# Attention's q stack in the place of the first stage's weight remainders, and wide products for scale and offset

**Profiler page.** How to read it: one execution, slowest core, us unless ns; L and a number is a source line. 1 busy time by engine, 2 the same in 40 slices (tenths; PEclk the granted TensorE clock), 3 DMA queues, 4 the chain that set the end, 5 groups by cost and what they waited for, 6 DMA issues and landing times. The chain is left out here.

```text
span 3591.9 us, 47122 instructions
## 1 busy us (share of the span) xinstructions
PE 3431.2 (96%) x16672; PEld 2241.0 (62%) x16672; DVE 2077.5 (58%) x3325; ACT 1514.0 (42%) x2789; POOL 2018.6 (56%) x1613
## 2 busy tenths in 40 slices
PE   7999899999999999999999959999999995999998
PEld 5777445545454545545455438888888883778876
DVE  5776677777777777777777435222222213354554
ACT  2332366666666666666666732111111112122121
POOL 3654388798878978888888812222222223343342
PEclk9999999999999999999999979999999997999999
DMA  4555686868778686877865543222222213222221
GB/s 173 182 172 203 119 152 118 156 134 143 145 139 156 121 156 133 142 144 140 155 123 106 120 139 88 79 68 74 71 71 62 69 36 132 86 87 77 72 87 42
DMA packets 176737, 419.32 MB, mean 117 GB/s; under 512 B 15382, under 2 KB 62998, under 8 KB 151670
## 3 DMA queue, kind: packets, MB, share of 16 engines
q1 hardware_dynamic: 153606, 249.59, 26.4%
q0 software_dynamic: 22896, 166.73, 24.0%
HBM read 162.25 MB, written 87.03 MB: 69 GB/s over the span
## 5 line engine op out<-in xcount | busy, mean ns | idle before, releaser
L845 DVE TENSOR_REDUCE part_max<-ps_att 128x1 f32<-128x512 f32 x1972 | 1226.8, 684 | 381.6 <-PE ps_att L763 381.5
L891 ACT ACTIVATE probs<-ps_att 128x512 f32<-128x512 f32 x2048 | 1063.6, 603 | 533.1 <-PE ps_att L735 469.8
L942 POOL TENSOR_TENSOR prob_sums<-prob_sums,probs 128x512 f32<-128x512 f32 x884 | 1142.9, 1536 | 55.2 <-DMA probs<-probs 55.2
L787 PE MATMUL ps_att<-probs,v_tok 128*32 128x512 f32 x4096 | 547.2, 606 | 0.0
L1433 POOL TENSOR_TENSOR ff_g_lo<-ff_g,ff_g_hi 128x512 fp32r<-128x512 f32 x128 | 165.6, 1294 | 548.2 <-DVE ff_g_hi L1394 548.2
L735 PE MATMUL ps_att<-q_stack,k_first 97*128 97x512 f32 x768 | 326.6, 425 | 6.1 <-ACT probs L891 5.8
L735 PE MATMUL ps_att<-q_stack,k_stack 97*128 97x512 f32 x768 | 321.0, 426 | 8.1 <-ACT probs L891 7.5
L1302 ACT ACTIVATE ff_g<-ps_ff 128x512 f32<-128x512 f32 x128 | 76.8, 600 | 578.5 <-PE ps_ff L1186 578.5
L763 PE MATMUL ps_att<-k_first,q_stack 96*128 96x512 f32 x756 | 302.5, 400 | 7.3 <-DMA q_stack<-qk 7.3
L763 PE MATMUL ps_att<-k_stack,q_stack 96*128 96x512 f32 x768 | 303.6, 395 | 0.0
L1923 POOL TENSOR_TENSOR av_gated_lo<-av_full,av_gated_hi 128x512 fp32r<-128x512 f32 x64 | 94.5, 1477 | 313.8 <-ACT av_gated_hi L1760 313.8
(11 more groups left out here) (205 smaller groups left out, 5528.0 us busy)
## 6 DMA issues: line engine op xcount, KB each, us to landing
probs<-probs POOLq DMA_DIRECT2D x159, 1024.0 KB, 8.6
q_stack<-qk SPq DMA_DIRECT2D x144, 128.0 KB, 7.0
qk<-rot_hi SPq DMA_DIRECT2D x64, 256.0 KB, 6.5
qk<-rot_lo SPq DMA_DIRECT2D x64, 256.0 KB, 2.5
av_gate_rows<-gate SPq DMA_DIRECT2D x64, 256.0 KB
k_stack<-qk SPq DMA_DIRECT2D x24, 512.0 KB, 10.7
k_first<-qk SPq DMA_DIRECT2D x18, 512.0 KB, 10.7
x_in_sb<-in_x SPq DMA_DIRECT2D x8, 1024.0 KB, 7.0
```

What stands on the lines that cost most here:

```text
L787: mm = nc.tensor.matmul(o_ps[rows, :], t["v"][:, steps[w]["b"], k, rows], t["p"][:, w % PR, h, :], start=(k == 0), stop=(k == LT - 1))
L845: nc.vector.tensor_reduce(t["pm"][:, r, k:k + 1], mx[mx_uses % 3], AX.X, ALU.max)\
L891: nc.scalar.activation(t["p"][:, at % PR, h, :], sT[(at * G + h) % 3], ACT.Exp)\
L942: nc.gpsimd.tensor_tensor(x, first, t["p"][:, w % PR, h, :], ALU.add).then_inc(s["acc_done"], 1)
```

**Old kernel.**

| | before |
|---|---|
| median of 3 runs | 3592.47 us |
| profiled execution, its own time | 3593.72 us |
| its span | 3591.9 us |
| TensorE (PE) busy | 3431.2 us, 96% |
| VectorE (DVE) busy | 2077.5 us, 58% |
| GpSimd (POOL) busy | 2018.6 us, 56% |
| ScalarE (ACT) busy | 1514.0 us, 42% |
| first stage / attention begins | 0 us / about 395.7 us |

**Computes.**

```python
scale = t_emb @ w_scale                  # 2 x 512, one row for each batch entry
offset = t_emb @ w_offset
h = layer_norm(x) * scale + offset
q = rotary(h @ wq / sqrt(512)); k = rotary(h @ wk); v = h @ wv
a = softmax(einsum('bhik,bhjk->bhij', q, k))
y = einsum('bhij,bhjv->bhiv', a, v)
...                                      # output projection, MLP, the second block
```

**Change tried.**

`qkv_lo` and `q_stack` become one tile, allocated around both stages. The first stage loads block 1 of q (a third of the stack) behind its last store of v; attention's own first q load and its wait are gone. Scale and offset: instead of 32 products with 128 x 128 weights and 2 columns, 8 products with 128 x 2 of `cond` as weights and 512 columns give rows, which VectorE copies out of PSUM and TensorE turns into columns with 8 transposes. In the first x block the copy to the high part moves from ScalarE to VectorE, and ScalarE does its four affines ahead of the weights.

```diff
--- before.py
+++ after.py
@@ -90,7 +90,7 @@
         def sb(name, shape, dt=F32):
             return ctx.enter_context(nc.sbuf_tensor(name, shape, dt))
 
-        wh, wl = sb("qkv_hi", [P, DC, 3 * D], F32R), sb("qkv_lo", [P, DC, 3 * D], F32R)
+        wh, wl = sb("qkv_hi", [P, DC, 3 * D], F32R), t["q"]
         tab = sb("rotary", [P, 2, L])
         cond, b1 = sb("cond", [P, DC, B]), sb("b1_in", [P, DC])
         x = sb("x_in_sb", [P, 2, TT, D])
@@ -106,13 +106,14 @@
         raw = vst[:].rearrange("p a g j n -> p a (g j n)").rearrange("p a (f n) -> p a f n", f=DC)
         op = x[:].rearrange("p a j f -> p (a j f)").rearrange("p (k n) -> p k n", k=DC)
         ff, q1 = hf, hl[:, 0, 0, :]
+        vrow = rot
         kept = vst[:, 0].rearrange("p g j n -> p (g j n)").rearrange("p (i n) -> p i n", i=4)
         pieces = [(i, slice(i * D, (i + 1) * D), slice(f, f + 2), float(D) ** -0.5 if i == 0 else 1.0)
                   for i in range(3) for f in (0, 2)]
-        s = phase(nc, ctx, "pre_cond_in pre_w_in pre_ident_set pre_mem_set pre_vec_done pre_vec_out pre_tab_in0 pre_tab_in1 "
+        s = phase(nc, ctx, "pre_cond_in pre_w_in pre_ident_set pre_mem_set pre_vec_rows pre_vec_kept pre_vec_done pre_vec_out pre_tab_in0 pre_tab_in1 "
                            "pre_wq_in0 pre_wq_in1 pre_w_hi pre_w_lo pre_x_in0 pre_x_in1 pre_stats pre_aggr pre_var pre_root "
                            "pre_rstd pre_xn pre_turned pre_full pre_hi pre_lo pre_mm pre_rot_ops pre_rot pre_rhi pre_rlo "
-                           "pre_v_out pre_b1_out pre_ones_set pre_head_in0 pre_head_in1 pre_head_in2 pre_head_in3 pre_q1_in "
+                           "pre_v_out pre_b1_out pre_ones_set pre_head_in0 pre_head_in1 pre_head_in2 pre_head_in3 pre_q1_in pre_q_in "
                            "pre_mx_free pre_neg_max pre_mt_out pre_max_set pre_op_in pre_b_in pre_wp_mm pre_wp_out "
                            "pre_wp_stored0 pre_wp_stored1 pre_wp_stored2 pre_wp_stored3 "
                            "pre_st_h0 pre_st_h1 pre_st_h2 pre_st_h3 pre_st_l0 pre_st_l1 pre_st_l2 pre_st_l3 "
@@ -208,6 +209,11 @@
                     sp.wait_ge(s["v_out"], TT * (n + 1))
                     sp.dma_start(a["v"][b, :, nn * TT * P:(nn + 1) * TT * P].rearrange("(g p) n -> p g n", p=P),
                                  vst[:, n % 2].rearrange("p g j n -> p g (j n)")).then_inc(s[f"st_v{n % 2}"], 16)
+                for part, hl_at in enumerate((0, 1, 0)):
+                    for half in range(2):
+                        src = a["qk"][0, 0, hl_at, half * 64:half * 64 + 64, TB:2 * TB].rearrange("(h i) t -> i h t", h=G)
+                        at = part * KD + half * HD
+                        sp.dma_start(t["q"][at:at + HD, :, 0:TB].bitcast(F32), src).then_inc(s["q_in"], 16)
                 for i in range(HC):
                     if i == HC // 2:
                         sp.wait_ge(s["mt_out"], 1)
@@ -223,11 +229,14 @@
                 for i in range(2):
                     sp.wait_ge(s[f"st_v{i}"], 16 * NA // 2)
                 sp.wait_ge(s["max_set"], 16 * G)
+                sp.wait_ge(s["q_in"], STACK)
 
             @block.tensor
             def _(pe):
                 def wait_bank(kind, number):
                     i = at_use[kind, number]
+                    if i == 4:
+                        pe.wait_ge(s["vec_kept"], 2)
                     if i == 5:
                         pe.wait_ge(s["vec_out"], 2)
                     if i >= 6:
@@ -277,6 +286,21 @@
                                                   w[:, f, 2 * D:3 * D],
                                                   start=(m == 0 and f == 0), stop=(m == 2 and f == DC - 1))
                     mm.then_inc(s["mm"], 1)
+
+                def modulation():
+
+
+                    for k in range(DC):
+                        for v, w in enumerate((wa, wb)):
+                            mm = nc.tensor.matmul(ps[32 * v:32 * v + B, 6, :], cond[:, k, :], w[:, k, :],
+                                                  start=(k == 0), stop=(k == DC - 1))
+                    mm.then_inc(s["vec_rows"], 1)
+                    pe.wait_ge(s["vec_kept"], 2)
+                    for v in range(2):
+                        for f in range(DC):
+                            at = (v * DC + f) * B
+                            mm = nc.tensor.transpose(ps[:, 7, at:at + B], vrow[0:B, v, f * P:(f + 1) * P], c["ident"][0:B, 0:B])
+                    mm.then_inc(s["vec_done"], 1)
 
                 def vectors(out, w, f):
                     for k in range(DC):
@@ -316,11 +340,7 @@
                 turn(0, 1)
                 pe.wait_ge(s["cond_in"], 16)
                 pe.wait_ge(s["w_in"], 32)
-                for v, w in enumerate((wa, wb)):
-                    for f in range(DC):
-                        at = (v * DC + f) * B
-                        mm = vectors(ps[:, 7, at:at + B], w, f)
-                mm.then_inc(s["vec_done"], 1)
+                modulation()
                 turn(0, 2)
                 turn(0, 3)
                 m = 0
@@ -408,6 +428,9 @@
 
                 stats(0)
                 normed(0)
+                dve.wait_ge(s["vec_rows"], 1)
+                for v in range(2):
+                    nc.vector.tensor_copy(vrow[0:B, v, :], ps[32 * v:32 * v + B, 6, :]).then_inc(s["vec_kept"], 1)
                 dve.wait_ge(s["vec_done"], 1)
                 n_vec = DC * B
                 nc.vector.tensor_copy(c["scale"][:], ps[:, 7, 0:n_vec]).then_inc(s["vec_out"], 1)
@@ -419,6 +442,9 @@
                                                    in1=wh[:, rows, cols].bitcast(F32), op0=ALU.mult, op1=ALU.subtract)\
                         .then_inc(s["w_lo"], 1)
 
+                for f in range(DC):
+                    dve.wait_ge(s["full"], f + 1)
+                    nc.vector.tensor_copy(hh[:, 0, f, :], hf[:, f, :]).then_inc(s["hi"], 1)
                 weight_lo(0)
                 weight_lo(1)
                 for f in range(DC):
@@ -472,6 +498,8 @@
                         act.wait_ge(s["lo"], u - DC + 1)
                     nc.scalar.activation(hf[:, f, :], ps[:, u % 2, :], ACT.Identity, bias=of_v[:, f, n // NB:n // NB + 1],
                                          scale=sc_v[:, f, n // NB:n // NB + 1]).then_inc(s["full"], 1)
+                    if n == 0:
+                        return
                     act.wait_ge(s["full"], u + 1)
                     if n >= 2:
                         wait_done(act, "v", (n - 1) * TT - 1)
@@ -501,13 +529,9 @@
                     nc.scalar.activation(wh[:, rows, cols], raw[:, i % 2, rows], ACT.Copy, scale=scale).then_inc(s["w_hi"], 1)
 
                 act.wait_ge(s["vec_out"], 2)
-                affine(0, 0)
-                affine(0, 1)
-                weight_hi(0)
-                weight_hi(1)
-                affine(0, 2)
-                affine(0, 3)
-                for u in range(2, len(pieces)):
+                for f in range(DC):
+                    affine(0, f)
+                for u in range(len(pieces)):
                     weight_hi(u)
                 root(1)
                 for n in range(NA):
@@ -659,7 +683,6 @@
                 sp.wait_ge(s["l_kept"], i + 1)
                 sp.dma_start(a["lS"][g * G:(g + 1) * G, cols], t["l"][0::KD, :]).then_inc(s["l_stored"], 16)
 
-            load_q(0, 0, 1, "q_first1")
             sp.dma_start(t["v"][:, 0].rearrange("p k n -> p (k n)"), a["v"][0, 0:P, :]).then_inc(s["v_first"], 16)
             load_q(0, 0, 2, "q_first2")
             for at, st in enumerate(steps):
@@ -748,8 +771,8 @@
                     pe.wait_ge(s[f"q_in{n}"], STACK * (unit + 1))
                 elif unit:
                     pe.wait_ge(s[f"q_in{n}"], STACK * unit)
-                else:
-                    pe.wait_ge(s[f"q_first{n}"], STACK)
+                elif n == 2:
+                    pe.wait_ge(s["q_first2"], STACK)
 
             def maxima(st, k):
 
@@ -963,11 +986,11 @@
             return ctx.enter_context(nc.sbuf_tensor(name, shape, dt))
 
         t = dict(
-            t, k1=sb("k_stack", [S3 + 1, G, L], F32R), q=sb("q_stack", [S3 + 1, G, L - TB], F32R),
+            t, k1=sb("k_stack", [S3 + 1, G, L], F32R),
             v=sb("v_tok", [P, B, LT, P]), p=sb("probs", [P, PR, G, TB]), acc=sb("prob_sums", [P, 2, G, TB]),
             o=sb("o_sb", [P, TB]), l=sb("l_sb", [P, TB]))
         ps = ctx.enter_context(nc.psum_tensor("ps_att", [P, 8, 512], F32))
-        names = ("q_in0 q_in1 q_in2 q_in3 q_first1 q_first2 v_first k_in v_in mx_full mx_free neg_max max_set0 max_set1 "
+        names = ("q_in0 q_in1 q_in2 q_in3 q_first2 v_first k_in v_in mx_full mx_free neg_max max_set0 max_set1 "
                  "score exp pv psum acc_done paired0 paired1 l_in recip rl_stored sum_done o_kept l_kept y_stored l_stored "
                  "ones_set")
         s = phase(nc, ctx, " ".join("at_" + n for n in names.split()))
@@ -1954,6 +1977,7 @@
```

(1 more changed line is left out.)

**Estimate beforehand.** TensorE, 96% busy, was taken as the bound, so only its idle time at opening and seam could be won. Seam 6.5 us plus opening 1.5 us made 8 us of 3592.5: 3584.5 us expected, between 3579 and 3592.

**After the run.** Run time stayed within half a per cent, down by 0.46%.

| | before | after |
|---|---|---|
| median of the runs timed together (6 each) | 3591.93 us | 3578.39 us |
| lowest to highest | 3590.37 to 3604.18 us | 3573.79 to 3595.27 us |
| ratio, 95% interval | | 0.9954 (0.9938 to 0.9970) |
| profiled execution, its own time / span | 3593.72 / 3591.9 us | 3573.79 / 3572.0 us |
| scale and offset ready, ScalarE's first affine | 29.47 us | 22.96 us |

The ratio says 16.5 us saved (3592 x 0.0046), 10.8 to 22.3 us by its interval, and the two medians lie 13.5 us apart; 8 us were forecast. The profiled execution after is the quickest of its six, so its 19.9 us are more than the typical saving.

The account below looks back on a forecast made before the run.

Parts of the forecast that it names:

- a gain ahead of its full stretch carries to the end: From 56 us on TensorE is full, so what the opening wins carries to the end.
- about 1.5 us remains: Opening: scale and offset ready 2 to 4 us earlier, 1.3 us given back, about 1.5 us left as net gain.
- scale and offset 2 to 4 us earlier: Opening: with wide products, copies and turns, scale and offset are ready 2 to 4 us earlier.
- 1.3 us for the new order of the first x block: Opening: four affines and VectorE's copies now precede the second weight remainder, which releases the second x load; 1.3 us lost.
- priced at 7 to 10 us: Opening: eight wide products, 0.85 us each at full speed, some cold, replace 64 narrow records taking 13.8 us.
- about as priced: Opening: two copies out of PSUM, 1.2 us, and eight turns, about 1 us, newly on the path.
- net 6.5 us: Seam between first stage and attention: the 7.35 us q wait goes, up to 2 us of value wait comes.
- The 7.35 us wait for q: Seam: attention's first maxima wait 7.35 us for q rows launched at 395.67; loading them within the first stage removes it.
- At most 2 us of new wait for the values: Seam: values land by about 402.5 to 404.6, TensorE asks near 402.6, so up to 2 us of wait.
- the prediction's 6.9 us: Attention's start: slow TensorE does 16 matmuls at 0.43 us, about 6.9 us, before asking for values.
- the lower bound, 402.5 us: Seam: early end of the forecast landing of the values, 402.5 to 404.6, their load starting near 395.7.
- The way in which it might have ended slower: Half-speed wide products (13.7 us) plus copies and turns, and value load stalling attention beyond 7 us won: about 3596 us.

**Why the prediction was too small: the opening, priced at 1.5 us, was worth about 7.**

The change saved 16.5 us by the timed ratio of 0.9954 (0.9938 to 0.9970; the medians are 13.5 us apart), and 8 us were forecast. The main cause of the saving is two separate gains, both ahead of the long stretch in which TensorE is full: the wide products start everything behind them about 7 us sooner, and the q block loaded within the first stage saves about 7 us by attention's second output. The first was mis-sized.

**TensorE is the bound, and a gain ahead of its full stretch carries to the end: right on the whole.** From attention's second output to its last the saving grew by just 1.9 us, from 17.96 to 19.86 us. That it stayed so even is in part luck. This stretch took 1559.5 us before and 1556.7 to 1566.2 us in the seven other traces; with the q stack and its load alone, a trace that was 6.5 us ahead at the second output had lost all of it by the last (2079.38 against 2079.21 us). The timed ratio, over six executions of each, is the firmer witness.

**The opening, "about 1.5 us remains": wrong, this is the step that failed.** The prediction had scale and offset 2 to 4 us earlier, took off 1.3 us for the new order of the first x block, and kept 1.5 us. Attention began at 395.67 us before and at 387.95 us after, 7.7 us sooner. With the change's opening alone (wide products and new order) it began at 388.96 us, with the wide products alone at 389.1 us, and with the old opening at 395.6 to 396.5 us. Two terms of that sum were off.

- The products were priced at 7 to 10 us, one after the other. They took 5.06 us, since scale's rows go to PSUM partitions 0 and 1 and offset's to 32 and 33: the diff puts the two sets in different columns of TensorE, and their records start within 0.01 us of each other. Writing both to partitions 0 and 1 (in two banks) made them take turns, 8.2 us, inside the range priced, and attention began 2.9 us later. The Trainium skill (TensorEngine Tiling (Array Packing), Key Properties) has it that "Tiles operate independently" and can multiply in parallel; the trace agrees. Copies (1.39 us) and turns (0.66 us) were about as priced. Scale and offset were ready 6.5 us sooner, not 2 to 4.
- The new order of ScalarE was charged 1.3 us. From the first affine to the second x load it took 6.72 us before and 6.99 us after, 0.3 us more; the wide products with the old order took 6.72 us too, and brought attention to nearly the same time (389.1 us). The prediction does not say how its 1.3 us came about.

So the second x load went out 6.2 us sooner (29.95 against 36.19 us). That block was turned 6.9 us sooner, since it also landed faster. The last 0.8 us, up to attention's 7.7, is within the 0.9 us by which attention's begin varies with the old opening.

**The seam, "net 6.5 us": near in size, but only in part by the predicted path.** The 7.35 us wait for q went. At most 2 us of new wait for the values was foreseen; TensorE asked for them 6.7 us after attention's begin, as the prediction's 6.9 us had it, but they landed after 9.6 us where 8.9 was the most foreseen (no row gave the lower bound, 402.5 us). The wait was 3.06 us, and TensorE ran slow again behind it: the second value product came 5.6 us after the first instead of 3.1. So the changed kernel's first output came only 1.7 us sooner after attention's begin (63.7 against 65.4 us); its other 8.5 us came in the second block.

With the q stack and its load alone there was no such wait, and the start went about as forecast, 7.6 us sooner by the second value product; 4.2 us of that were left at the first output and 6.5 us at the second. That this meets the forecast to the digit is luck. In three traces with attention's loads as before the second output came 121.9 to 124.1 us after its begin, in three with the new one 113.8 to 117.6 us, 7 us between the means; at the first output the means are 3.2 us apart. With the other two q loads put off as well, the values landed in 6.3 us, and the wait and the slow stretch behind it were gone.

**Not foreseen: the stop in attention's second block.** The trace before has 3.8 us of idle TensorE near 475 us and slow products behind it (granted clock 0.50 from 478 to 486 us). The transfers that sum pairs of probabilities took up to 17.2 us beside the q loads; GpSimd, which adds the sums, fell behind, ScalarE waited 3.89 us for it, and TensorE for ScalarE.

With only the fourth q block loaded later, the kernel before took 3591.15 us against 3597.39 us, and the stop fell to 0.5 us. The trace of the changed kernel has none, and so shows 10.2 us for the seam instead of 6.5. That is luck in part. With the q stack and its load alone 3.8 us of such waits were there, and 2.2 us with the changed kernel's own loads and the products in the same columns. In seven of the eight traces the block is long (55.7 to 58.7 us) where GpSimd's first addition came 29.7 us or more after attention's begin, and short (50.1 to 52.8 us) where it came by 27.9 us. The eighth, with two q loads put off, breaks the pattern: 18.4 us and 55.9 us. Like stops come in later blocks of every trace: from the ninth output to the tenth took 50.0 to 59.0 us. So q loads beside the pair sums fit as a cause, but the rest of it is open, and the change makes this stop rarer or smaller at best.

Opening 6.5 to 7.7 us and seam 6.5 to 7 us make 13 to 15 us, inside the timed interval of 10.8 to 22.3 us. What is left over is within the scatter of single runs. Timed alone, the opening gave 9 to 20 us and the seam 2 to 14 us by their intervals; these don't add up more closely than that.

**The way in which it might have ended slower** asked for wide products at half speed throughout and a stall of the values beyond the 7 us won. From the fifth record of each set on the products started 0.43 us apart and not 0.85, and the stall was 3.06 us.

**What to carry to other kernels.**

Read in the diff where a product's rows land in PSUM: two thin products in different groups of 32 partitions can share TensorE, and then the pair costs what one does. A gain ahead of a long full stretch of the bounding engine is kept to the end on average, though a single trace may lose or win several us on the way; so the first 50 us deserve as careful a sum as the loop, and the timed runs must bear the trace out. A load taken out of a crowded start can pay twice, for its own wait and for the transfers that it no longer slows; ask of each load left there whether it is needed yet.

**What the runs showed of the hardware that was not expected.**

- Eight float32 products with two weight columns and 512 moving columns took 5.06 us (5.5 and 5.7 in two other kernels) in pairs at different partitions, and 8.2 us at the same partitions. The 32 products that they replaced, with 128 weight columns and 2 moving ones, took 13.8 us.
- The recorded granted clock can miss a slow stretch. From 15 to 44 us the trace before reads 1.00 throughout (2.4 GHz), though four turns took 1.09 us at 30.39 us and 0.60 us at 55.58 us; the changed kernel's trace reads 1.00 from 15 to 20 us, though the wide products started 0.81 to 0.85 us apart up to 17.94 us and 0.43 us apart from 18.61 us on. At attention's start the record and the products agree: before, products are 0.43 us apart from 403.8 to 409.1 us and 0.24 us after, and the record has 0.50 (1.2 GHz) for 404 to 408 us and 0.85, a mean of both levels, for 408 to 412 us. The spacing of like products is the better witness. The two stretches, with the busy time of PE, PEld, DVE, ACT and POOL, the granted clock, the DMA share and GB/s:

```profile
404.00:408.00 4.00, 4.00 (x10) 3.13 (x11) 2.77 (x4) 2.16 (x4) 0.00 (x0) 0.50 1.05 233
408.00:412.00 4.00, 4.00 (x20) 2.28 (x19) 2.93 (x5) 2.44 (x6) 0.33 (x1) 0.85 1.08 151
```

- A transfer that adds 1024 KB in SBUF into other 1024 KB there lands after 8.6 us in the median of 159. The first at attention's start took 17.2 us before and 14.7 us after, but 13.8 to 21.8 us, up to the addition behind it, in three kernels that changed only one part. When the 768 KB of the fourth q block went later it was in by 10.1 us at most (issued at 412.14, the addition starts at 422.24 without a wait for it).
